# A five-layer graph attention network: rows kept in processing order, and products of layers 1 and 2 from high and low parts

**Profile.** How to read it: one execution, slowest core, us unless ns; L and a number is a source line. 1 busy time by engine, 2 the same in 40 slices (tenths; PEclk the granted TensorE clock), 3 DMA queues, 4 the chain that set the end, 5 groups by cost and what they waited for, 6 DMA issues and landing times.

```text
span 4982.6 us, 77265 instructions
## 1 busy us (share of the span) xinstructions
PE 4029.1 (81%) x16447; PEld 2917.9 (59%) x16447; DVE 3032.9 (61%) x7282; ACT 2048.5 (41%) x5310; POOL 2543.4 (51%) x3685
## 2 busy tenths in 40 slices
PE   6999966899993899995577888883899999456676
PEld 3555533455551456663577888882899999222222
DVE  4124517666665776665756566656776666466676
ACT  0101103444441344552455666661334444255666
POOL 4760016744434764444565454544764443466665
PEclk9999988999996999997788999996999999555555
DMA  5323324444223444323555554443554432365644
GB/s 186 104 89 105 122 82 133 149 146 132 94 88 107 147 151 145 108 97 102 167 177 177 173 179 144 146 145 107 166 173 157 133 100 92 121 201 191 201 153 143
DMA packets 191849, 689.06 MB, mean 138 GB/s; under 512 B 57324, under 2 KB 58476, under 8 KB 191584
## 3 DMA queue, kind: packets, MB, share of 16 engines
q0 software_dynamic: 160400, 601.34, 37.4%
q1 hardware_dynamic: 31200, 85.63, 5.0%
HBM read 559.55 MB, written 232.17 MB: 159 GB/s over the span
## 4 chain that ended last, share of the span: by engine, by line
PE 41%; DVE 22%; issue 16%; POOL 9%; DMA 7%; ACT 3%; DVEq 2%; POOLq 1%; ACTq 0%; SPq 0%
PE zps L385 27%; PE zps L381 11%; POOL near L646 6%; DVE acc L1082 3%; DMA near<-z_rows,gidx 3%; DVE stats L1178 3%; DMA node_tab<-stage 3%; PE tps L443 3%; DVE acc L1080 3%; DVE acc L1175 1%; DVE near L1073 1%; ACT h L546 1%; DVE e_s L1039 1%; DVE mean_var L1181 1%; DMA z_rows<-zout,sidx 1%
## 5 line engine op out<-in xcount | busy, mean ns | idle before, releaser
L646 POOL DMA_INDIRECT near<-z_rows,gidx x1000 | 1184.9, 1185 | 458.8 <-issue 257.3
L385 PE MATMUL zps<-whole_odd,whole_turned 128*128 128x396 f32 x3792 | 1290.6, 501 | 67.7 <-DVEq L873 34.4
L385 PEld LDWEIGHTS zps<-whole_odd,whole_turned 128*128 128x128 f32 x3792 | 720.4, 192 | 597.7 <-issue 52.4
L381 PE MATMUL zps<-halves_odd,halves_turned 128*128 128x348 f32 x4266 | 758.8, 341 | 171.2 <-DVE halves_turned L1198 169.3
L381 PEld LDWEIGHTS zps<-halves_odd,halves_turned 128*128 128x128 f32 x4266 | 737.1, 204 | 182.3 <-issue 180.1
L565 ACT ACTIVATE whole_turned<-tps,bias_t 128x128 f32<-128x128 f32 x1580 | 433.9, 378 | 796.1 <-PE tps L443 795.8
L381 PE MATMUL zps<-halves_even,halves_turned 128*128 128x386 f32 x3792 | 706.8, 346 | 34.1 <-DVE halves_turned L1198 34.1
L381 PEld LDWEIGHTS zps<-halves_even,halves_turned 128*128 128x128 f32 x3792 | 683.6, 193 | 38.5 <-issue 38.5
L385 PE MATMUL zps<-whole_even,whole_turned 128*128 128x386 f32 x1896 | 641.9, 496 | 31.9 <-DVE whole_turned L1195 31.9
L486 ACT ACTIVATE zout<-zps 128x792 f32<-128x792 f32 (+2 forms) x395 | 337.0, 853 | 688.5 <-PE zps L385 656.9
L1073 DVE TENSOR_TENSOR near<-near,w_s 128x1536 f32<-128x1536 f32 (+4 forms) x237 | 533.8, 2252 | 112.6 <-DVE w_s L1058 74.3
(11 more groups left out here) (195 smaller groups left out, 4580.4 us busy)
## 6 DMA issues: line engine op xcount, KB each, us to landing
z_rows<-zout SPq DMA_DIRECT2D x79, 396.0 KB, 3.4
whole_turned<-in_x_tiles SPq DMA_DIRECT2D x79, 384.0 KB, 3.2
near<-z_rows,gidx POOLq DMA_INDIRECT x1000
whole_even<-in_L_gnn_W SPq DMA_DIRECT2D x2, 3072.0 KB, 17.6
z_rows<-zout,sidx POOLq DMA_INDIRECT x316, 3.4
whole_odd<-in_L_gnn_W SPq DMA_DIRECT2D x2, 2304.0 KB, 12.4
whole_even<-in_L_gnn_W POOLq DMA_DIRECT2D x1, 3072.0 KB, 13.4
whole_odd<-in_L_gnn_W SPq DMA_DIRECT2D x1, 3072.0 KB, 12.2
```

Of the source, the lines that this page charges most:

```text
L381: mm = pe.matmul(zps[:, T.par, g, 0:L.cols], left, right, start=(c == 0 and k == 0), stop=(c == L.kc - 1 and k == 2))
L385: mm = pe.matmul(zps[:, T.par, g, 0:L.cols], hT[:, T.par, c * P:(c + 1) * P], w_sb[a][:, c, g * L.cols:(g + 1) * L.cols], start=(c == 0), ...
L646: pool.indirect_dma_start(out=target, out_offset=None, in_=table, in_offset=bass.IndirectOffsetOnAxis(ap=index, axis=0), bounds_check=ROWS ...
```

**Old kernel.**

- median of 3 runs: 4,978.98 us (4,978.0 to 4,987.29)
- profiled execution: span 4,982.6 us
- PE / PEld busy: 4,029.1 us (81%) / 2,917.9 us (59%)
- DVE busy: 3,032.9 us (61%)
- ACT busy: 2,048.5 us (41%)
- POOL busy: 2,543.4 us (51%)
- chain that ended last: PE 41%, DVE 22%, issue 16%, POOL 9%, DMA 7%, ACT 3%

**Computes.**

```python
z = (x @ W).reshape(N, heads, dim)
el, er = sum(z * attn_l, -1), sum(z * attn_r, -1)
e = leaky_relu(el[src] + er[dst], 0.2)
alpha = softmax of e over the edges of each dst
out = segment_sum(alpha * z[src], dst) + bias
# layers 0 to 2: out += z (heads x dim: 12x64, 12x64, 1x768); elu after 0 and 1
# x = layernorm(x + out) after layer 2
# layers 3 and 4: 8x128 with relu, then 1x768
# x = layernorm(x + out) after layer 4
```

**Patch.** Rows of z after layer 0, and the rows of y between the two networks, are kept in processing order (by rank). Own rows of layers 1 to 4, the y rows of the last stage, and the stores of z and y become plain transfers issued on SP. Neighbours are looked up by rank: a table of ranks is written, and the three neighbour indices of each tile are gathered through it while layer 0 runs; each further step looks its rows' ranks up as well. Layers 1 and 2 join the products from parts; their elu is computed as min(exp(v), 1) + relu(v) - 1 in two halves, with the low part taken in the same pass as the -1. `rows_used` is signalled before the layer-norm statistics. Score columns of layers 1 and 2 and the split of layer 1's weights come after the index tables' first part.

```diff
-SPLIT = (3, 4)
+SPLIT = (1, 2, 3, 4)
+EARLY = (2, 3, 4)
+HALF = D // 2
...
 # sync
+            for a in range(5):
...
+                def own_rows(T):
+                    if isinstance(T.t, int) and T.t < 2:
+                        sp.wait_ge(rows_used, base)
+                    else:
+                        sp.wait_ge(rows_used, T.t + base - 1)
+                    sp.dma_start(near[:, T.par, 0, 0:L.width], tile_of(z_dram[a], T)).then_inc(own_in[T.par], 16)
+                    if a == 4:
+                        sp.dma_start(resid[:, T.par, :], tile_of(y_dram, T)).then_inc(y_in[T.par], 16)
+                def store_z(T):
+                    sp.wait_ge(z_ready, T.t + base + TILES + 1)
+                    sp.dma_start(tile_of(z_dram[a + 1], T), zout[:, T.par, 0:LAYERS[a + 1].width]).then_inc(z_out[T.par], 16)
+                def store_y(T):
+                    sp.wait_ge(normed_ready, T.t + 1)
+                    sp.dma_start(tile_of(y_dram, T), h[:, T.par, 0:D]).then_inc(y_out[T.par], 16)
...
 # tensor
+                            if second_half is not None and g == 0 and c == L.kc // 2:
+                                pe.wait_ge(hT_ready, second_half)
...
 # scalar, take_h
-                        act.activation(relus[:, 0:D], hT[:, T.par, 0:D], ACT.Relu, scale=-1.0, bias=slots[:, 5:6]).then_inc(achain, 1)
-                        act.wait_ge(achain, elus + 1)
-                        act.activation(expo[:, 0:D], relus[:, 0:D], ACT.Exp, scale=-1.0).then_inc(elu_ready, 1)
+                        for c in range(M.kc):
+                            s = slice(c * P, (c + 1) * P)
+                            act.activation(expo[:, s], tps[:, s], ACT.Exp, bias=bias_t[:, a, c:c + 1])
+                            relu = act.activation(full[:, T.par, s], tps[:, s], ACT.Relu, bias=bias_t[:, a, c:c + 1])
+                            if c == M.kc // 2 - 1:
+                                relu.then_inc(elu_ready, 1)
+                        relu.then_inc(tps_read, 1)
+                        return
...
+                def take_hi(T):
+                    for half in range(2):
+                        s = slice(half * HALF, (half + 1) * HALF)
+                        act.wait_ge(elu_done, (T.t + base) * 2 + (half + 1))
+                        act.activation(hT_hi[:, T.par, s], hT_full[:, T.par, s], ACT.Identity, bias=slots[:, 5:6]).then_inc(hi_ready, 1)
...
 # gpsimd
+            def rank_of(t, k):
+                pool.indirect_dma_start(
+                    out=ridx_tab[:, t, k:k + 1], out_offset=None, in_=rank_tab,
+                    in_offset=bass.IndirectOffsetOnAxis(ap=idx_tab[:, t, k:k + 1], axis=0),
+                    bounds_check=ROWS - 1, oob_is_err=False).then_inc(ranks_in, 16)
+            for t in range(TILES):
+                rank_of(t, 1)
...
-                    if norm:
-                        rows_of(x_rows if a == 2 else y_dram, resid[:, T.par, :], gidx[:, T.par, 0:1], resid_in[T.par])
-                    for k in range(2):
+                    if a == 2:
+                        rows_of(x_rows, resid[:, T.par, :], gidx[:, T.par, 0:1], resid_in[T.par])
+                    for k in range(1 if a else 0, 2):
                         rows_of(z_dram[a], near[:, T.par, k, 0:L.width], gidx[:, T.par, k:k + 1], gathered[T.par])
...
+                                for k in range(2):
+                                    rows_of(rank_tab, gplace[:, k:k + 1], gsrc[:, k:k + 1], place_in)
+                                pool.wait_ge(place_in, ranked * 32 + 32)
...
-                    to_rows(z_dram[a + 1], zout[:, T.par, 0:LAYERS[a + 1].width], sidx[:, T.par, :], z_out[T.par])
...
 # vector
+            score_columns(1)
+            split_weights(1)
+            score_columns(2)
...
+                    dve.sem_inc(rows_used, 1)
                     if norm:
                         for g in range(2):
                             link(dve.bn_stats(stats[:, g, :], v[:, g * (D // 2):(g + 1) * (D // 2)]))
...
-                    dve.sem_inc(rows_used, 1)
...
-                        dve.scalar_tensor_tensor(hT[:, T.par, 0:D], hT[:, T.par, 0:D], -1.0, expo[:, 0:D], ALU.max, ALU.add).then_inc(hT_ready, 1)
+                        for half, s in enumerate(halves_of_h):
...
+                            dve.scalar_tensor_tensor(v, expo[:, s], 1.0, v, ALU.min, ALU.add).then_inc(elu_done, 1)
+                        for half, s in enumerate(halves_of_h):
+                            dve.wait_ge(hi_ready, first + half)
+                            dve.scalar_tensor_tensor(hT_lo[:, T.par, s], hT_full[:, T.par, s], -1.0, hT_hi[:, T.par, s].bitcast(F32),
+                                                     ALU.add, ALU.subtract).then_inc(hT_ready, 1)
```

More of the change, by code:

```diff
@@ L29 @@
 RING = 4
+RANKED = 8
 START, LEN, SELF, NODE, SRC = 0, 1, 2, 3, 4
@@ L118, in gat_program @@
         place_tab = nc.dram_tensor("place_tab", (ROWS, ROW), I32).ap()
-        odd = max(LAYERS[0].size + LAYERS[1].size, 2 * LAYERS[3].size)
-        even = max(LAYERS[2].size + LAYERS[3].size, 2 * LAYERS[4].size)
+        rank_tab = nc.dram_tensor("rank_tab", (ROWS, 1), I32).ap()
+        odd = max(2 * LAYERS[a].size for a in (1, 3))
+        even = max(LAYERS[0].size + max(LAYERS[a].size for a in EARLY), 2 * LAYERS[2].size, 2 * LAYERS[4].size)
         places = {"odd": odd, "even": even, "turned": 4 * DW}
@@ L233, in gat_program @@
         sides_in = [sem(f"sides_in{a}") for a in range(5)]
-        early_in = {a: sem(f"early_in{a}") for a in SPLIT}
+        early_in = {a: sem(f"early_in{a}") for a in EARLY}
         early_used = sem("early_used")
@@ L246, in gat_program @@
         gcopied = sem("gcopied")
-        scopied = sem("scopied")
+        fcopied = sem("fcopied")
+        rank_ready = sem("rank_ready")
+        rank_out = sem("rank_out")
+        idx_ready = sem("idx_ready")
+        ranks_in = sem("ranks_in")
         ycopied = sem("ycopied")
@@ L268, in gat_program @@
         cleared = sem("cleared")
+        y_in = [sem(f"y_in{i}") for i in range(2)]
         resid_in = [sem(f"resid_in{i}") for i in range(2)]
         gathered = [sem(f"gathered{i}") for i in range(2)]
+        own_in = [sem(f"own_in{i}") for i in range(2)]
         rows_used = sem("rows_used")
@@ L281, in gat_program @@
         src_in = sem("src_in")
+        place_chain = sem("place_chain")
+        place_in = sem("place_in")
         acc_ready = sem("acc_ready")
         elu_ready = sem("elu_ready")
+        elu_done = sem("elu_done")
         summed = sem("summed")
@@ L292, in gat_program @@
         y_out = [sem(f"y_out{i}") for i in range(2)]
+        out_out = [sem(f"out_out{i}") for i in range(2)]
         block = ctx.enter_context(nc.Block())
@@ L332, in load_bias @@
                 sp.dma_start(bias[:], biases[a].to_broadcast([P, L.out])).then_inc(bias_in, 16)
-            for a in range(3):
+            for a in range(2):
                 load_weights(a)
@@ L337, in _ @@
             load_bias(2)
-            early, later = SPLIT
+            early = EARLY[0]
             sp.dma_start(w_early[early][:, :, 0:LAYERS[early].out], weights[early].rearrange("(c p) n -> p c n", p=P)).then_inc(early_in[early], 16)
-            load_sides(early)
-            load_sides(later)
+            for a in EARLY:
+                load_sides(a)
             def store_z0(T):
@@ L358, in _, with tile_of, step @@
             store_z0(LAST)
[L359 to L365, removed]
+            def tile_of(table, T):
+                return table.rearrange("(t p) n -> t p n", p=P)[bass.ds(T.t, 1)].rearrange("t p n -> (t p) n")
+            for a in range(5):
+                L = LAYERS[a]
+                base = a * TILES
+                if a < 3:
+                    sp.wait_ge(mm_done, TILES * (a + 1))
+                    load_weights(a + 2)
+                if a == 3:
+                    sp.wait_ge(rows_used, TILES * 3)
+                    load_bias(4)
+                if a:
+                    for i in range(2):
+                        sp.wait_ge(z_out[i], 16 * USES[i] * a)
+                if a == 4:
+                    for i in range(2):
+                        sp.wait_ge(y_out[i], 16 * USES[i])
+                def own_rows(T):
[4 more added lines that the diff above has]
+                    sp.dma_start(near[:, T.par, 0, 0:L.width], tile_of(z_dram[a], T)).then_inc(own_in[T.par], 16)
+                    if a == 4:
+                        sp.dma_start(resid[:, T.par, :], tile_of(y_dram, T)).then_inc(y_in[T.par], 16)
[5 more added lines that the diff above has]
+                    sp.dma_start(tile_of(y_dram, T), h[:, T.par, 0:D]).then_inc(y_out[T.par], 16)
+                lag = 6 if a == 2 else 5
+                def step(T):
+                    if a:
+                        own_rows(T)
+                    if a == 2 and not (isinstance(T.t, int) and T.t < 3):
+                        store_y(T.back(3))
```

(151 more changed lines are left out.)

53 lines of the change are left out of this document (30 added, 23 removed).

**After the run.** New time over old: 0.9692, so faster.

The kernel after takes 4,825.58 us (median of 4 runs, 4,823.42 to 4,828.21) against 4,978.57 us: a ratio of 0.9692 (95% interval 0.9678 to 0.9705), 153 us less.

| stage | before, us | after, us | difference |
|---|---|---|---|
| up to the first scores | 718.5 | 716.6 | -2 |
| multiplies for layer 1 | 814.1 | 808.7 | -5 |
| multiplies for layer 2 | 802.7 | 835.6 | +33 |
| multiplies for layer 3 | 1,060.0 | 881.8 | -178 |
| multiplies for layer 4 | 878.2 | 869.8 | -8 |

A forecast was written before the change was run, and what follows sets the result against it. TensorE was taken to bound the stages multiplying for layers 1 and 2, gathers and buffer waits the last stage. Terms -85 - 100 - 80 + 55 = -210 us gave 4,770 us, range 4,630 to 4,880 us.

The forecast's parts named there:

- Products from parts: Stages multiplying for layers 1 and 2: TensorE's need falls to about 7.2 us a tile; about 85 us gained over both.
- VectorE's time a tile: Same two stages: 5.6 us busy, over 1.1 us more for elu, plus gaps between dependent operations; taken as 7.8 us.
- The rival named in the forecast: Same two stages: VectorE, waiting for ScalarE, needs over 9 us a tile, look-ups add fully; about 5,030 us; slower given 0.05.
- the look-ups' 40: Four layers: a second dependent look-up in each step for rows with many edges costs about 40 us.
- The last stage: Last stage, 720 us: two gathers fewer, run beside the rest, buffer freed earlier; 1.3 us a tile, 100 us gained.
- The middle stages from rows: First twenty, heavy tiles of the middle stages and the normed stage multiplying for layer 3: may give 80 us.
- Second look-ups and moved set-up: Second look-ups in four layers, about 40 us, and score columns and weight split before layer 0 ends, about 15 us: +55.

**Why the time was right and most of its terms were not.**

The kernel was forecast at 4,770 us, within 4,630 to 4,880, and takes 4,825.6. That it lies in the range is luck: the sum came out near because errors cancelled. In the order of the runs: moving one loop in the program, with nothing else of the change, takes the kernel before from 4,977.7 to 4,859.6 us (-118); the rows in processing order, with the loop in a place where it is not loaded again either, take it to 4,752.9 us (-107); products from parts for layers 1 and 2 on top take it back up to 4,825.6 us (+73). **The main cause of the gain is thus the placing of VectorE's loop, by accident, with the rows' new order close behind; the products from parts are a loss.** The shares hang on what is put in first. Where neither kernel loads the loop again, the whole change is worth 34 us (4,859.6 against 4,825.6 us); where both do, it costs 95 us (4,977.7 against 5,073.1 us). Of the 210 us that were forecast for what the change does by design, 34 are shown.

- *Products from parts, forecast -85 us: measured +73 us.* That TensorE bounds those stages before, and that parts need less of it, was right (7.4 us a tile, forecast 7.2; 42 records at its 0.169 us make 7.1). The step that failed is VectorE's time a tile, set at 7.8 us: it is 8.65 and 8.9. Its work was sized well (376.98 of 480 us, that is 6.8 us a tile; forecast 5.6 and over 1.1); the gaps between its dependent operations were taken as about 1 us and are about 1.9 and 2.1. The trace before held most of that: of 8.6 us a tile VectorE was busy 5.6 and waited 1.25 for ScalarE (43.6 us in 35 tiles), which leaves 1.8 us of gaps. With the neighbour's row not weighed on VectorE in those two stages, the light tiles (one neighbour) fell by 0.8 us each and the kernel to 4,734.7 us, so its chain, and not TensorE's, is the limit there. The rival named in the forecast (VectorE over 9 us a tile) came close in this; its 5,030 us is not added up there (60 tiles at 9 us in place of 8.6 and 8.4 are some 60 us, and the look-ups' 40 would come on top). The heavy tiles (more than one neighbour) lost more each, 1.1 and 1.4 us, as against 0.1 and 0.55 for the light ones: early in the stage for layer 1, TensorE waits 40 of 190 us for VectorE's low parts, where without parts it waits 15 of 180 for VectorE's elu.
- *The last stage, forecast -100 us: measured +1 us.* The step that failed is that the gathers set the tile there: of 152 us in 500 in which VectorE was idle, it waited 40 for gathered rows, and most of the rest is gaps between its own dependent operations. VectorE's waits in 500 us of that stage, first of the kernel before, then of the kernel after (L1039 and L1155 are the tile's first score, L1080 and L1196 the first weighted sum):

```profile
DVE e_s L1039 <- DMA near<-z_rows,gidx: 40.2, 52, 3.6
DVE acc L1080 <- DVE w_s L1056: 37.3, 63, 0.7
```

```profile
DVE acc L1196 <- DVE w_s L1172: 36.9, 63, 0.7
DVE e_s L1155 <- issue: 35.5, 63, 0.7
```

  Where the gathers no longer cost 40 us, an issue time of about the same size stands ahead of the same operation. The change adds a wait and semaphore increments there; that these are the new time is likely, and no run took them out. By tile, the heavy ones gained (from 10.1 to 9.3 us in the mean, some 13 us over 19), the light ones lost 0.1 us each, and the first two, which have the second look-ups, lost 11 us. A low busy share (68% here) is no sign of a free engine when its operations depend on each other.
- *The middle stages from rows, forecast -80 us: measured -109 us* (rows alone against the kernel before with its loop moved: -23, -15, -65 and -6 us in the stages for layers 1 to 4, and +1 in the last), with the look-ups of the next item in it; without these it is some -130 us. Right in kind, and more than forecast: in the stages for layers 1 and 2 the heavy tiles fall from 10.9 to 10.0 us and the light ones stay; with the loading gone the stage for layer 3 still waited 86 us in 600 for gathered rows, and with own rows and stores as plain transfers it does not. Which of the transfers, the shorter queue on GpSimd, or the earlier release does it was not separated.
- *Second look-ups and moved set-up, forecast +55 us.* The first two tiles of the stages for layers 2 to 4 and of the last took 64, 59, 64 and 55 us before, and 70, 66, 75 and 66 with the rows in processing order alone: +35 us, near the 40 forecast. The set-up cost nothing (717 us against 719 to the first scores).
- *What was missed: 118 us of code loading.* In the kernel before, VectorE's loop of the stage for layer 3 was loaded again in every turn: with 28 idle instructions ahead of it, and nothing else changed, its stops (207 us in that stage) went, the packets of the instruction queue fell from 243 to 63, and the kernel took 4,859.6 us. With 163 such instructions ahead of the same loop of the kernel after and 93 behind it, stops (246 us) and packets (246) came back, and it took 5,073.1 us. The loading stood in the page before (243 packets of the instruction queue, with no second page to show that this is many) and in the chain that ended last, where time without a visible cause ("issue") is 26% from 2,320 to 3,400 us, in a stage for which the forecast worked out no sum. For the whole kernel that share is no sign: 16% before, 18% with the loop moved.

In the built programs the loop in question has some 280 instructions before and ten more after. The Trainium skill, "Runtime: NRT & Kernel Launch", section "Instruction fetch mechanics", says that most engines hold 512 instructions, in two blocks of 256 (TensorE more), and that a taken branch to outside those two must fetch its block before it goes on. Worked out from that page's figures, a loop of more than 257 instructions reloads in every turn if it touches three blocks, and whether it does hangs on where it starts. The runs agree: the same loop body, moved by 28 or by 163 instructions, stops reloading or starts to. Where the blocks' borders lie, and how many blocks the loop touches, no trace here shows.

**What to carry to other kernels.**

Ahead of sizing a stage, look at the instruction queue and at waits that end in "issue": stops of some microseconds that come back once in a turn of a long loop were code loading here, and a few idle instructions ahead of the loop may be worth more than a redesign (118 us here); when a kernel with changed code gets faster in a stage whose work did not change, move the loop alone before crediting the change. To move work from one engine to the next, add up the next engine's whole chain a tile from the timeline, gaps included, not its busy time. And test the halves of a change alone: here, with the loop in a good place, one was worth 107 us and the other cost 73.

**What the runs showed of the hardware.**

The stops of a reloading loop of two tiles took 5.6 us a turn in the kernel before, the longest 4.6 us, and 6.7 us a turn in the kernel after with its loop moved, the longest 6.6 us. What they cost the kernel differed by more, 3.2 and 6.7 us a turn, since in the kernel before the wait for gathered rows went on beside them (31 us with them, 148 us without). The share that the instruction queue takes of the DMA engines is no guide to it: 246 packets, 2.02 MB, show as 0.1%, and go with 249 us.
